# Sparse attention: the channel-swapped projections as a permutation of the plain ones

### Which function is being tuned?

```python
def _rope(x, hd):
    ...
    x1, x2 = (xh[..., 0::2], xh[..., 1::2])
    out = jnp.stack([x1 * cos - x2 * sin, x1 * sin + x2 * cos], axis=-1)
    return out.reshape(b, s, d)
...
q = _rope(x @ Wq, HD)
k = _rope(x @ Wk, HD)
v = x @ Wv
...
ck = jnp.einsum('bnkd,k->bnd', kb, wk_comp)
...
imp = sc.mean(axis=(1, 2))
_, top_idx = jax.lax.top_k(imp, TOPK)
```

### What was edited?

The swapped weights are gone. ScalarE copies each plain projection from PSUM to a new SBUF tile, and one product with a 128 x 128 permutation matrix turns that tile into the swapped projection. VectorE's cosine product reads the tile in SBUF. The products are issued so that projection r+1 stands ahead of the permutation of r. ScalarE's copy of the stream to x_row is made in two halves between those copies.

```diff
-    names_w = ("wq", "wqs", "wk", "wks", "wo")
-    w = {n: st.sb(n, [P, C, D]) for n in names_w}
+    names_w = ("wq", "wk", "wo", "swap")
+    w = {n: st.sb(n, [P, P] if n == "swap" else [P, C, D]) for n in names_w}
+    raw = st.sb("rope_raw", [P, 2, W])
...
-                for r in range(8):
+                def projected(r):
                     which, m, t = r // 4, (r // 2) % 2, r % 2
                     if r == 1:
                         pe_.wait_ge(s["pT_moved"], ONE + 3 * NQ * NG * b)
                     if r >= 2:
+                        pe_.wait_ge(s["raw_kept"], ONE + b * 8 + r - 1)
+                    for c in range(C):
+                        mm = pe_.matmul((T_ if r % 2 else S_)[:, 0, :], w[("wq", "wk")[which]][:, c, m * P:(m + 1) * P],
+                                        x(c, t * W, W), start=c == 0, stop=c == C - 1)
+                    mm.then_inc(s["rope_mm"], 1)
+
+                def swapped(r):
+                    pe_.wait_ge(s["raw_kept"], ONE + b * 8 + r + 1)
+                    if r >= 2:
                         pe_.wait_ge(s["ropes"], ONE + b * 8 + r - 1)
-                    for k, name in enumerate((("wq", "wqs"), ("wk", "wks"))[which]):
-                        for c in range(C):
-                            mm = pe_.matmul((T_ if r % 2 else S_)[:, k, :], w[name][:, c, m * P:(m + 1) * P],
-                                            x(c, t * W, W), start=c == 0, stop=c == C - 1)
-                    mm.then_inc(s["rope_mm"], 1)
-
-                pe_.wait_ge(s["x_copied"], ONE + b + 1)
+                    pe_.matmul((T_ if r % 2 else S_)[:, 1, :], w["swap"][:], raw[:, r % 2, :], start=True, stop=True) \
+                        .then_inc(s["swap_mm"], 1)
+
+                for r in range(9):
+                    if r < 8:
+                        projected(r)
+                    if r >= 1:
+                        swapped(r - 1)
+
+                pe_.wait_ge(s["x_copied"], ONE + C * (b + 1))
...
-                act.wait_ge(s["v_mm"], ONE + b * NQ)
-                act.copy(xb[:], xf[:, :, bass.ts(b, S)]).then_inc(s["x_copied"], 1)
+                for r in range(8):
+                    act.wait_ge(s["rope_mm"], ONE + b * 8 + r + 1)
+                    if r >= 2:
+                        act.wait_ge(s["swap_mm"], ONE + b * 8 + r - 1)
+                        act.wait_ge(s["ropec"], ONE + b * 8 + r - 1)
+                    act.copy(raw[:, r % 2, :], (T_ if r % 2 else S_)[:, 0, :]).then_inc(s["raw_kept"], 1)
+                    if r == 1:
+                        act.wait_ge(s["v_mm"], ONE + b * NQ)
+                        act.copy(xb[:, 0, :], xf[:, 0, bass.ts(b, S)]).then_inc(s["x_copied"], 1)
+                    if r == 3:
+                        act.copy(xb[:, 1, :], xf[:, 1, bass.ts(b, S)]).then_inc(s["x_copied"], 1)
                 for r in range(4):
...
-                    dve.wait_ge(s["rope_mm"], ONE + b * 8 + r + 1)
+                    dve.wait_ge(s["raw_kept"], ONE + b * 8 + r + 1)
                     dve.wait_ge(s["roped"], ONE + b * 8 + max(r - 1, 0))
-                    dve.tensor_tensor(t1[:, r % 2, :], src[:, 0, :], cos[:, x], ALU.mult).then_inc(s["ropec"], 1)
+                    dve.tensor_tensor(t1[:, r % 2, :], raw[:, r % 2, :], cos[:, x], ALU.mult).then_inc(s["ropec"], 1)
+                    dve.wait_ge(s["swap_mm"], ONE + b * 8 + r + 1)
                     dve.tensor_tensor(t2[:, r % 2, :], src[:, 1, :], sin[:, x], ALU.mult).then_inc(s["ropes"], 1)
...
-        swapped = np.arange(D) ^ 1
-        io["nsa_wqs"], io["nsa_wks"] = io["nsa_wq"][:, :, swapped], io["nsa_wk"][:, :, swapped]
+        io["nsa_swap"] = np.eye(P, dtype=np.float32)[np.arange(P) ^ 1]
```

More of the change, by code:

```diff
@@ L1395, in sparse_attention @@
              "attT_moved wo_done x_added peT_w pe_sum pew0 ones_set carrier").split()
-    s = {n: st.sem(n) for n in names}
+    s = {n: st.sem(n) for n in names + ["raw_kept", "swap_mm"]}
     def head(g, j):
```

### What did one profiled run look like?

The page is one execution under the profiler, slowest core; times in us unless marked ns, Lnnn a source line. Parts: engine busy times, 40 slices in busy tenths (PEclk is TensorE's granted clock), DMA queues, the critical chain, the costliest instruction groups (busy, mean ns, idle before and its releaser), DMA issues. The chain is left out here.

```text
span 4946.7 us, 61437 instructions
## 1 busy us (share of the span) xinstructions
PE 4013.8 (81%) x18142; PEld 2726.8 (55%) x18142; DVE 3191.2 (65%) x7279; ACT 1967.5 (40%) x4207; POOL 503.2 (10%) x655
## 2 busy tenths in 40 slices
PE   6566666666576557779898999889998999999999
PEld 3444444454455343437676767533333777777776
DVE  4999999999999947956565656533335333333333
ACT  5344444444444215845343435455553111111112
POOL 1111111111111111010000000011111000000000
PEclk7576666666666658989899988899999999999999
DMA  0000000000000010010000000000003000000001
GB/s 20 6 9 9 7 7 8 9 7 8 9 7 7 7 45 26 0 34 1 1 1 1 1 1 1 22 0 0 0 0 128 9 1 9 9 9 9 9 5 64
DMA packets 53163, 62.87 MB, mean 13 GB/s; under 512 B 6335, under 2 KB 34545, under 8 KB 52160
## 3 DMA queue, kind: packets, MB, share of 16 engines
q1 hardware_dynamic: 50816, 58.99, 3.6%
q0 software_dynamic: 1024, 0.28, 0.2%
q10 hardware_dynamic: 1088, 0.84, 0.1%
HBM read 43.29 MB, written 16.25 MB: 12 GB/s over the span
## 5 line engine op out<-in xcount | busy, mean ns | idle before, releaser
L2646 DVE TENSOR_TENSOR mesa_far_products<-mesa_U 128x1760 f32<-128x1760 f32 (+3 forms) x224 | 401.7, 1793 | 0.0
L2654 DVE TENSOR_TENSOR mesa_far_products<-mesa_far_products 128x128 f32<-128x128 f32 (+22 forms) x656 | 398.6, 608 | 3.3
L1796 DVE TENSOR_REDUCE nsa_top<-nsa_scores 128x4 f32<-128x256 f32 (+2 forms) x384 | 181.8, 529 | 207.2 <-PE nsa_scores L1515 207.2
L2095 PE MATMUL mesa_bank<-mesa_identity,mesa_k_beta 128*128 128x128 f32 x64 | 21.0, 430 | 280.2 <-ACT mesa_solution L2245 280.2
L2137 PE MATMUL mesa_bank<-mesa_v,mesa_weights 128*128 128x16 f32 x1024 | 185.2, 323 | 74.8 <-DVE mesa_weights L2583 56.6
L2137 PEld LDWEIGHTS mesa_bank<-mesa_v,mesa_weights 128*128 128x128 f32 x1024 | 183.3, 272 | 110.5 <-DVE mesa_weights L2583 84.3
L2086 PE MATMUL mesa_bank<-mesa_kk,all_x 128*128 128x136 f32 x1024 | 206.0, 362 | 41.9 <-issue 34.0
L2070 PE MATMUL mesa_bank<-mesa_log_f_upto,mesa_after 128*128 128x512 f32 x256 | 226.1, 981 | 6.1 <-ACT all_x L2297 5.1
L2086 PEld LDWEIGHTS mesa_bank<-mesa_kk,all_x 128*128 128x128 f32 x1024 | 186.8, 261 | 61.7 <-issue 59.3
L2297 ACT ACTIVATE all_x<-mesa_bank 128x512 f32<-128x512 f32 x128 | 76.0, 597 | 358.3 <-DVE mesa_weights L2583 330.7
L1545 PE MATMUL nsa_out<-nsa_v_comp_before_tile,nsa_probT 128*128 128x34 f32 x1024 | 204.5, 283 | 2.9 <-ACT nsa_prob_selT L1633 2.9
(11 more groups left out here) (489 smaller groups left out, 9956.6 us busy)
## 6 DMA issues: line engine op xcount, KB each, us to landing
x_out<-all_x SPq DMA_DIRECT2D x16, 512.0 KB, 7.5
all_x<-x_out SPq DMA_DIRECT2D x15, 512.0 KB, 7.2
mesa_x_chunk<-in_x SPq DMA_DIRECT2D x32, 128.0 KB, 2.5
mesa_x_residual<-in_x SPq DMA_DIRECT2D x32, 128.0 KB, 2.5
x_out<-mesa_wo_out SPq DMA_DIRECT2D x32, 128.0 KB, 2.2
x_out<-ffn_x_tile SPq DMA_DIRECT2D x7, 512.0 KB, 3.1
ffn_h_w<-in_h1T SPq DMA_DIRECT2D x3, 1024.0 KB, 11.3
ffn_h_w<-in_h2T SPq DMA_DIRECT2D x3, 1024.0 KB, 14.7
```

Of the source, the lines that this page charges most:

```text
L1796: dve.tensor_reduce(mx[:, u, r, :], S_[:, :, cols], AX.X, ALU.max).then_inc(s["max_done"], 1)
L2646: a = step(dve.tensor_tensor(far_p[:, 0:rows * size, :].rearrange("p (i j) s -> p i j s", i=rows), U[:, 0:rows, r:DH + 1, :], U[:, r, 0:ro ...
L2654: a = step(dve.tensor_tensor(far_p[:, 0:half * size, :], far_p[:, 0:half * size, :], far_p[:, (left - half) * size:left * size, :], ALU.add))
```

### How long did it take before?

| | before |
|---|---|
| time, median of 3 | 4944.0 us (4942.63 to 4946.26) |
| the profiled execution's own time | 4948.5 us |
| its span | 4946.7 us |
| TensorE busy | 4013.8 us (81%) |
| VectorE busy | 3191.2 us (65%) |
| ScalarE busy | 1967.5 us (40%) |
| GpSimd busy | 503.2 us (10%) |
| the second sequence's projections (2415 to 2443 us): TensorE, VectorE, ScalarE busy | 28.00, 13.86, 3.85 of 28 us |
| the same stretch, granted TensorE clock | 0.96 |

### What was predicted before the run?

The prediction took TensorE to set the pace of the projection steps, with ScalarE's copies and splits cutting the gain to about 6 us for each of four sequences: 24 us less, so 4920 us, between 4912 and 4933.

### Did it help?

Run time stayed within half a per cent, down by 0.41%.

The changed kernel takes 4925.93 us (median of six, 4919.14 to 4927.21), the kernel before 4944.77 us (median of six runs, 4942.63 to 4948.26). The ratio is 0.9959, with a 95% interval of 0.9947 to 0.9972, so about 20 us less (14 to 26).

The account below looks back on a forecast made before the run.

Parts of the forecast that it names:

- a product at 0.86 us: Projection steps: one step of four 512-column products takes TensorE 3.44 us, so 0.86 us for each product.
- a step at 2.58 us: Projections of each sequence: a step of three products takes TensorE 2.58 us, still above VectorE's 2.02 us.
- ScalarE's copy of a projection, 0.59 us: Projection steps: ScalarE's copy out of PSUM, 0.59 us, runs beside the next product and should hide.
- 8.6 us of earlier end: End of the projections: the last plain projection ends after 22 products instead of 32, 8.6 us earlier.
- one row of 5.3 us: After the projections: ScalarE does its four pairs of key splits in a row, 4 x 1.33 = 5.3 us.
- the shortfall: Value copies: ScalarE's copy step and row of splits leave 6.1 us of the 8.6 us earlier end.
- that chain: ScalarE after the last plain projection: 0.8 us copy step, then 5.3 us of splits, 6.1 us; VectorE's sums end before.
- the 6 us: Each sequence up to its first scores: all that follows is serial, so about 6 us of gain remain.
- the way to a slower kernel: Value projections: TensorE's wait grows from 2.0 to about 3 us, then lower clock; 4968 us; chance of slower 0.03.
- The 7.20 us: Value projections: the 7.20 us that TensorE would run at the lower clock after a longer wait.
- The 12 us a sequence: Lower clock over value projections and small products behind: 12 us a sequence lost against 6 gained, giving 4968 us.
- The sum of 24 us: Whole kernel: about 6 us gained in each of four sequences, 24 us in all.

### Why was the prediction right?

The main cause: TensorE set the pace of the eight projection steps of each sequence, and the change takes one product of four from each. A step fell from 3.44 to 2.57 us. With four products put back and everything else as changed, the kernel took 4943.93 us against 4945.32 us of the kernel before, so the gain was gone; with one product of four left out of every step of the kernel before and nothing else changed, it took 4922.23 us, and the changed kernel 4925.93 us.

Point by point:

- The prediction priced a product at 0.86 us and a step at 2.58 us, still above VectorE's 2.02 us. Measured was 2.57 us, and VectorE still idled 0.56 us before its sine product. The Trainium skill, TensorE: Matmul & The Clock Gate, Part 1, states 215.7 ns from one back-to-back matmul of 512 columns to the next at 2.4 GHz, and its page FP8 and Floating Point Precision, TensorE Precision Notes, four passes for true FP32; an estimate from the two is 4 x 215.7 ns = 0.863 us, and the trace agrees.
- It said that ScalarE's copy of a projection, 0.59 us, hides beside TensorE's next product. The trace shows it beside the product with the permutation of the step before, and TensorE's products follow each other without a gap from the third step on.
- It said that 8.6 us of earlier end would shrink to 6.1 us, since ScalarE would do its eight splits of the keys in one row of 5.3 us. In the second sequence the last plain projection ended 8.2 us earlier, the row was 5.09 us, and ScalarE's work took 2.2 us of the 8.2 us: the value copies came 26.53 us after the start instead of 32.58 us, 6.05 us earlier. Over the four sequences they came between 5.65 and 7.5 us earlier, 6.6 us on average, and the importance product 6.2 us.
- It took the shortfall as ScalarE's, and said that VectorE's sums end before that chain. They do, but only 1.0 us before the importance product starts (at 2440.37 us of 2441.36 us in the second sequence). With ScalarE's splits moved behind the exponential of the gate, out of the way of the value copies, the importance product came only 0.4 us earlier, and the kernel took 4935.44 us, not less than the changed one.
- It said that all that follows until the first scores is serial, so that the 6 us would remain. From the importance product to the first scores it took 19.38 us before and 19.46 us after on average. That the two are equal is in part luck: the first and third sequence took 20.4 us instead of 18.8 and 18.7 us, and the last one 17.1 us instead of 20.0 us, with a granted clock of 0.88 instead of 0.67 over its last stretch. Why the clock was higher there is open.
- It named the lower clock of TensorE as the way to a slower kernel, if the wait in the value projections grew from 2.0 to about 3 us. The wait grew to 2.43 us. The mean granted clock over the value projections was 1.00 in the first and third sequence and 0.85 in the other two before, and 0.85 in all four after, so some of this price was paid: 7.20 us instead of 5.52 us for the last three quarters of them in those two. The 7.20 us that the prediction took as the length to be made longer were thus already partly at the lower clock. The price stayed small because VectorE's sums lay beside it: where the clock was 1.00 the importance product waited for these sums, and where it was 0.85 it came 0.84 us behind that moment. The small products right behind kept clock 1.00 in all four sequences. The 12 us a sequence that it set for this way come from no row; with the splits moved, where TensorE waited 3.48 us and the clock then fell, the stretch behind was 1.75 us longer.

The sum of 24 us was 24.6 us in the openings of the profiled runs; the medians differ by 18.8 us and the ratio gives 20 us (14 to 26). Of the difference, 1.6 us lie in the rest of the profiled runs, above all in the tile loops, whose lengths vary by several us from sequence to sequence in the kernel before too. The other 4 us come from the run that was profiled: that of the kernel before took 4948.5 us, 3.7 us above its median.

Windows view of the kernel before, value projections of the first and second sequence (columns: us; busy time and count of PE, PEld, DVE, ACT, POOL; granted clock; DMA share; GB/s):

```profile
2192.50:2202.80 10.30, 7.49 (x33) 5.80 (x32) 9.64 (x13) 4.82 (x19) 0.00 (x0) 1.00 0.00 0
2443.00:2454.10 11.10, 9.06 (x34) 6.96 (x33) 9.54 (x11) 4.33 (x17) 0.00 (x0) 0.85 0.00 0
```

Same work, same wait of 2.04 us within it, and two granted clocks.

### What carries over to other kernels?

Where an engine is back to back in a stretch and the next one idles before every step, work taken from the first is gained step by step until the second's chain is reached: price both before the change, here 2.58 against 2.02 us. Work that the change moves to an idle engine is free only while nothing else of that engine's program waits behind it: the copies were hidden, but the splits of the keys slid behind them and took 2.2 of the 8.2 us by which the last plain projection ended earlier. Before removing the next wait, look at where TensorE will idle instead: here a wait moved to the front of a serial chain of small products gave 0.4 us in front of it and cost 1.75 us behind it, on average over the four sequences of the two traces.

### What did the runs show of the hardware that was not expected?

A longer unbroken run of TensorE followed by one wait was worse than a broken one. With the value projections unbroken and a wait of 3.48 us behind them, the granted clock over the small products that follow was 0.50, 0.75, 0.50 and 0.56 in the four sequences (0.50 is the lower of the two levels, 1.2 GHz, and a value above it a mean of 1.2 and 2.4 GHz); with a wait of 2.43 to 2.56 us within the value projections it was 0.85 over these and 1.00 behind them, in all four. The Trainium skill, TensorE: Matmul & The Clock Gate, Part 1, says that the default state is throttled and activity releases the throttle; the fall behind the 3.48 us wait agrees with that. The same wait of 2.04 us left the clock over the value projections at 1.00 in two sequences and at 0.85 in two of the kernel before, and at 1.00 in one and 0.85 in three of the kernel before with three products a step, so a fall cannot be read off the length of one wait alone.
